# A decoder layer: the front's projections and the order of the last two steps are rearranged

## The edit

Step 0 is taken out of the loop and written out. The second batch's norm, q and v are projected there, and its k in step 1. The transposed context and its product with `U_w` stood in steps 0 and 1 in the banks of `sc`, as two transposes and two pairs of products; now they stand as one transpose in the front and five pieces in step 1, in banks 4 and 7. Batch 0's maxima use the banks of `mx` and `sc` in turn. All stacks are issued by SP (ScalarE issued batch 0's k stacks before). Step 9 and what follows it are written out in an explicit order for each engine, with other banks for the hidden products (`HIDDEN`), for the last rank product (`RANKS`), and two buffers for its copy; the output products are split in halves. On GpSimd the row buffers are filled in another order, and the low parts of `wo` and `uw` move to step 2.

```diff
         STEPS = B + 2
+        RANKS = (4, 4, 4, 6)
+        HIDDEN = (1, 0, 1, 0, 0, 1, 0, 1, 0, 0, 1, 0, 1, 0, 1, 0)
         LAST = B - 1
 
...
             weight("uw")
             sp.dma_start(cbuf[:], io["ctx"].rearrange("b s d -> s b d")).then_inc(w_in["ctx"], 16)
+            sp.wait_ge(rows_ok, 2)
+            for n in "qk":
+                for level in range(2):
+                    stack(0, n, level)
+            sp.wait_ge(rows_ok, 3)
+            for level in range(2):
+                stack(1, "q", level)
             for s in range(STEPS):
                 project, mid, late, _, _ = batches(s)
                 if late is not None:
                     place_max(late, 1)
-                if project is not None:
+                if s == 1:
+                    sp.wait_ge(rows_ok, 4)
+                    for level in range(2):
+                        stack(1, "k", level)
+                    place_max(0, 0)
+                elif project is not None and s > 1:
                     if project < 3:
-                        sp.wait_ge(rows_ok, 2 * project + 3)
+                        sp.wait_ge(rows_ok, 7)
                     else:
                         sp.wait_ge(sc_ps, HP * (project - 2))
                         clear_max(project)
                     for level in range(2):
                         stack(project, "q", level)
...
+            query_rows(0)
+            key_rows(0)
+            pool.wait_ge(const_ok, 2)
             rstd_of(0, 0, NT, 1)
             pool.wait_ge(ln_done[0], 1)
             value_buffer(0)
+            query_rows(1)
+            rstd_of(0, 1, NT, 2)
+            pool.wait_ge(ln_done[0], 2)
+            key_rows(1)
+            value_buffer(1)
             pool.memset(no_max[:].bitcast(F32), 0.0).then_inc(rows_ok, 1)
-            row_buffers(1)
-            for s in range(STEPS):
-                project, _, late, post, _ = batches(s)
+            query_rows(2)
+            key_rows(2)
+            value_buffer(2)
+            for s in range(1, STEPS - 1):
+                _, _, late, post, _ = batches(s)
                 if s + 1 < B:
...
-                dve.tensor_reduce(smax[:, c, :, :, i].rearrange("p t j -> p j t"), mx[:, :].rearrange("p (j t n) -> p j t n", j=2, t=NT), AX.X, ALU.max).then_inc(max_out, 1)
+                scored = sc if b == 0 and p % 2 else mx
+                dve.tensor_reduce(smax[:, c, :, :, i].rearrange("p t j -> p j t"), scored[:, :].rearrange("p (j t n) -> p j t n", j=2, t=NT), AX.X, ALU.max).then_inc(max_out, 1)
 
             def split_max(b, c):
...
             project_stats(0)
+            norm_apply(0, 1, xres[:, 0], xn, NT)
             weight_low("wq")
-            norm_apply(0, 0, xres[:, 0], xn, NT)
+            low_part(5, xT, xT_h, xT_l, 0)
             weight_low("wk")
-            for s in range(STEPS):
+            weight_low("wv")
+            project_stats(1)
+            dve.wait_ge(xT_ps, 1)
+            norm_apply(0, 2, xres[:, 1], xn, NT)
+            for b in range(2):
+                for c in range(NC):
+                    biased_low(b, "q", c, 5, qp, bq)
+                if b == 0:
+                    for c in range(NC):
+                        biased_low(0, "k", c, 7, kp, bk)
+                values(b, 6)
+                if b == 0:
+                    low_part(5, xT, xT_h, xT_l, 1)
+            for s in range(1, STEPS - 1):
                 project, mid, late, post, prev = batches(s)
+                if s == 1:
+                    project = None
...
                         pe.wait_ge(stacked[n][b % 3], stacks_due(n, b))
-                wait(pe, max_out, HP * b + p)
+                wait(pe, max_out, HP * b + p if b > 0 else p - 1)
                 for t in range(NT):
                     for j in range(2):
                         rows = slice(j * R, (j + 1) * R)
-                        last = pe.matmul(chunks(j)[:, t], qs[b % 3][rows, i, c, t * P:(t + 1) * P], ks[b % 3][rows, i, c],
+                        last = pe.matmul(chunks(j if b > 0 or p % 2 == 0 else 2 + j)[:, t], qs[b % 3][rows, i, c, t * P:(t + 1) * P], ks[b % 3][rows, i, c],
                                          start=True, stop=True, tile_position=(j * R, 0))
                 last.then_inc(max_ps, 1)
 
...
-                wait(pe, gel_ok, 2 * (n - 1))
                 for m, (a, b) in enumerate(TERMS):
                     for j in range(2):
                         rows, f = slice(j * R, (j + 1) * R), 2 * k + j
-                        last = pe.matmul(bank[n % 2 * 2 + j], parts_of["v1"][a][rows, f * P:(f + 1) * P], low[i % 2][b][rows],
+                        last = pe.matmul(bank[2 * HIDDEN[n] + j], parts_of["v1"][a][rows, f * P:(f + 1) * P], low[i % 2][b][rows],
...
             x_turned(0)
-            for s in range(STEPS):
+            pe.wait_ge(xT_l, 1)
+            pe.wait_ge(w_low["wq"], 1)
+            project_rows(5, "wq", xT).then_inc(ps["q"], 1)
+            pe.wait_ge(w_low["wk"], 1)
+            project_rows(7, "wk", xT).then_inc(ps["k"], 1)
+            pe.wait_ge(w_low["wv"], 1)
+            project_tokens(6, "wv", xT).then_inc(ps["v"], 1)
+            x_turned(1)
+            pe.wait_ge(low_ok["k"], NC)
+            context_turned(0, (4, 7))
+            pe.wait_ge(xT_l, 2)
+            project_rows(5, "wq", xT).then_inc(ps["q"], 1)
+            pe.wait_ge(v_ok, 1)
+            project_tokens(6, "wv", xT).then_inc(ps["v"], 1)
+            for s in range(1, STEPS - 1):
                 project, mid, late, post, prev = batches(s)
+                if s == 1:
+                    project = None
                 for p in range(HP):
                     if mid is not None:
                         max_scores(mid, p)
@@ -955,12 +1022,23 @@
                             wait(pe, v_ok, min(s, B))
                             post_xs(prev, 6)
                         if late is not None:
+                            if late == 0:
+                                pe.wait_ge(uq_relu, 2 * NC)
                             max_turned(late, 1, 7)
+                    if s == 1:
+                        if p == 0:
+                            pe.wait_ge(low_ok["q"], 2 * NC)
+                            project_rows(5, "wk", xT).then_inc(ps["k"], 1)
+                        if p in (1, 2):
+                            context_keys(0, p - 1, (4, 7))
+                        if p == 3:
+                            pe.wait_ge(uq_relu, NC)
+                            context_turned(1, (4, 7))
+                        if p in (5, 6):
+                            context_keys(1, p - 5, (4, 7))
...
```

More of the change, by code:

```diff
@@ L79, in decoder_layer @@
         minus_half, eps_sb = sb("minus_half", [P, FT]), sb("eps", [P, FT])
+        var_eps = [sb(f"var_eps{i}", [P, FT]) for i in range(3)]
         xres = sb("xres", [P, B, NT, D])
@@ L115, in decoder_layer @@
         gel = [probs[0][:, i].rearrange("p t s -> p (t s)") for i in range(4)]
-        rank2 = probs[1][:, 0].rearrange("p t s -> p (t s)")
+        rank2 = [probs[1][:, i].rearrange("p t s -> p (t s)") for i in range(2)]
         x2n = vsb[2][:].rearrange("p t h w -> p (t h w)").rearrange("p (t d) -> p t d", t=FT)
@@ L462, in ffn_rank, with ffn_out @@
                 dve.wait_ge(gel_used, NFP * (i + 1))
-                wait(dve, out_ps, 2 * i)
-                dve.tensor_copy(rank2, bank[4]).then_inc(r2_ok, 1)
-            def ffn_out(i):
+                wait(dve, out_ps, 2 * (i - 1))
+                dve.tensor_copy(rank2[i % 2], bank[RANKS[i]]).then_inc(r2_ok, 1)
+            def ffn_out(i, half, t):
                 dve.wait_ge(b2_added, i + 1)
[L468 to L471, removed]
+                dve.wait_ge(out_ps, 2 * i + half + 1)
+                y = xres[:, 2 * i + half]
+                dve.tensor_tensor(y, y, chunks(t), ALU.add).then_inc(y_ok, 1)
             project_stats(0)
+            norm_apply(0, 1, xres[:, 0], xn, NT)
             weight_low("wq")
-            norm_apply(0, 0, xres[:, 0], xn, NT)
+            low_part(5, xT, xT_h, xT_l, 0)
             weight_low("wk")
-            for s in range(STEPS):
+            weight_low("wv")
[12 more added lines that the diff above has]
+            for s in range(1, STEPS - 1):
                 project, mid, late, post, prev = batches(s)
+                if s == 1:
+                    project = None
                 for p in range(HP):
[L480 to L483, removed]
                     if p == 1 and prev is not None:
@@ L487, in _ @@
                         maximum(mid, p)
-                    if p == 0 and s + 1 < B:
+                    if p == 0 and project is not None:
+                        low_part(5, xT, xT_h, xT_l, project)
+                    if s == 1 and p == 1:
+                        for c in range(NC):
+                            biased_low(1, "k", c, 5, kp, bk)
+                    if p == (4 if s == 1 else 0) and s + 1 < B:
                         project_stats(s + 1)
@@ L519, in _ @@
```

(82 more changed lines are left out.)

258 lines of the change are left out of this document (106 added, 152 removed).

## What the kernel has to compute

```python
x = x + attn(layernorm(x), Wq, bq, Wk, bk, Wv, bv, Wo, bo)            # 16 heads, softmax(q k^T / 4) v
up = relu(layernorm(x) @ U_w.T); uq = D_param * relu(ctx @ U_w.T)
x = x + softmax(where(mask, -inf, up @ uq.T)) @ ctx                   # cross attention, 120 keys
h = gelu(layernorm(x) @ U1 @ V1 + b1)                                 # rank 64, 1024 hidden
x = x + h @ U2 @ V2 + b2
```

## Baseline

| what | value |
|---|---|
| time, median of 3 runs | 297.19 us (295.71 to 301.74) |
| the profiled execution's own time | 296.87 us |
| its span | 295.1 us |
| TensorE matmul busy | 253.1 us (86%) |
| VectorE busy | 197.4 us (67%) |
| ScalarE busy | 157.4 us (53%) |
| GpSimd busy | 85.1 us (29%) |
| DMA | 21.41 MB, mean 73 GB/s |
| chain that ended last | TensorE 65%, VectorE 18%, ScalarE 8%, issue 5%, DMA 2% |

### Profiler output for the unedited kernel

How to read it: one execution, slowest core, us unless ns; L and a number is a source line. 1 busy time by engine, 2 the same in 40 slices (tenths; PEclk the granted TensorE clock), 3 DMA queues, 4 the chain that set the end, 5 groups by cost and what they waited for, 6 DMA issues and landing times.

```text
span 295.1 us, 5409 instructions
## 1 busy us (share of the span) xinstructions
PE 253.1 (86%) x2088; PEld 178.9 (61%) x2088; DVE 197.4 (67%) x442; ACT 157.4 (53%) x263; POOL 85.1 (29%) x96
## 2 busy tenths in 40 slices
PE   0777787899899999999999999875989688979894
PEld 0665656666677878868768777643756445534442
DVE  3425648678887997988987987897399342426312
ACT  2331243566657567567557566654664751665360
POOL 7982555604024073023120020022137040004000
PEclk9998796899999999999999999999799997999999
DMA  6890269321130220320230230000000000022004
GB/s 186 178 306 16 107 198 251 110 110 49 66 111 10 107 111 8 109 109 9 109 111 7 109 111 4 0 4 2 0 2 1 2 0 1 0 73 71 0 0 142
DMA packets 17036, 21.41 MB, mean 73 GB/s; under 512 B 3427, under 2 KB 10659, under 8 KB 17011
## 3 DMA queue, kind: packets, MB, share of 16 engines
q1 hardware_dynamic: 16147, 20.15, 21.2%
q10 hardware_dynamic: 864, 0.92, 1.0%
HBM read 5.96 MB, written 2.10 MB: 27 GB/s over the span
## 4 chain that ended last, share of the span: by engine, by line
PE 65%; DVE 18%; ACT 8%; issue 5%; DMA 2%; ACTq 1%; SPq 0%; POOL 0%; DVEq 0%
PE bank L752 21%; PE bank L816 7%; PE mx L789 7%; DVE smax L382 5%; PE bank L930 5%; PE sc L803 4%; PE bank L847 2%; PE bank L758 2%; PE mx L919 2%; PE sc L840 2%; PE bank L876 2%; PE sc L919 2%; DVE stats L344 2%; DMA probs<-in_wv 2%; PE bank L940 2%
## 5 line engine op out<-in xcount | busy, mean ns | idle before, releaser
L382 DVE TENSOR_REDUCE smax<-mx 128x4 f32<-128x1024 f32 x64 | 77.9, 1216 | 14.7 <-PE mx L789 14.2
L602 ACT ACTIVATE probs<-sc 128x1024 f32<-128x1024 f32 x64 | 65.5, 1023 | 41.6 <-PE sc L803 40.8
L262 POOL TENSOR_TENSOR var_eps<-mv,eps 128x2 f32<-128x2 f32 (+1 forms) x20 | 4.0, 201 | 175.8 <-DVE mv L349 175.5
L789 PE MATMUL mx<-ks,qs 64*128 64x256 f32 x256 | 33.3, 339 | 11.5 <-DVE smax L382 11.2
L789 PEld LDWEIGHTS mx<-ks,qs 64*128 64x128 f32 x256 | 19.9, 192 | 25.7 <-DVE smax L382 14.4
L816 PE MATMUL bank<-probs,v 128*32 128x256 f32 x512 | 35.0, 392 | 0.0
L803 PE MATMUL sc<-qs,ks 64*128 64x256 f32 x256 | 27.3, 291 | 0.6 <-ACT probs L602 0.6
L803 PEld LDWEIGHTS sc<-qs,ks 64*128 64x128 f32 x256 | 20.4, 192 | 3.0 <-issue 1.4
L816 PEld LDWEIGHTS bank<-probs,v 128*32 128x32 f32 x512 | 13.6, 111 | 10.9 <-issue 2.7
L930 PE MATMUL bank<-probs,u_sb 128*64 128x512 f32 x64 | 17.6, 641 | 0.7 <-ACT probs L653 0.7
L271 POOL TENSOR_SCALAR xn<-xres,mv,rstd 128x256 f32<-128x256 f32 x14 | 17.1, 1226 | 0.7
(11 more groups left out here) (157 smaller groups left out, 618.5 us busy)
## 6 DMA issues: line engine op xcount, KB each, us to landing
qs<-q_h SPq DMA_DIRECT2D x16, 256.0 KB
ks<-k_h SPq DMA_DIRECT2D x14, 256.0 KB, 2.5
qs<-q_l SPq DMA_DIRECT2D x8, 256.0 KB
out_y<-xres SPq DMA_DIRECT2D x8, 256.0 KB, 2.2
ks<-k_l SPq DMA_DIRECT2D x7, 256.0 KB, 2.4
xres<-in_x SPq DMA_DIRECT2D x1, 1280.0 KB, 6.8
cbuf<-in_ctx SPq DMA_DIRECT2D x1, 960.0 KB, 11.5
xres<-in_x SPq DMA_DIRECT2D x3, 256.0 KB, 3.1
```

The lines of the kernel that those rows point to most:

```text
L382: dve.tensor_reduce(smax[:, c, :, :, i].rearrange("p t j -> p j t"), mx[:, :].rearrange("p (j t n) -> p j t n", j=2, t=NT), AX.X, ALU.max) ...
L602: act.activation(probs[g % 2][:, p % 2 * 2:p % 2 * 2 + 2], sc[:, :].rearrange("p (j t n) -> p j t n", j=2, t=NT), ACT.Exp, scale=SCALE).th ...
L789: last = pe.matmul(chunks(j)[:, t], qs[b % 3][rows, i, c, t * P:(t + 1) * P], ks[b % 3][rows, i, c], start=True, stop=True, tile_position= ...
```

## A guess before measuring

The prediction took TensorE to bound the steady steps (busy 22.73 of 23 us), which the change leaves alone. It summed 7 us at the front and 5 us at the end to 12 us off 297: 285 us, range 277 to 293.

## On the chip

New time over old: 0.9219, so faster.

The kernel takes 273.71 us (median of 4 runs, 271.51 to 276.63) against 297.24 us before (4 runs, 295.71 to 301.74): a ratio of 0.9219, 95% interval 0.9133 to 0.9305. The profiled execution took 273.83 us, its span is 272.0 us against 295.1. Some executions of a kernel run longer than its others (301.74 us before, 276.63 after, 286.82 and 289.43 with the old front and the new end, 277.9 with one rank buffer): the ratios and the times of the experiments leave them out, and of the trace with one rank buffer, which is of such an execution, only single waits are used.

What follows compares the result with a forecast made beforehand.

Steps and rivals of the forecast that it cites:

- 7 us at the front: Step with the first maxima, 24 to 46 us: a second bank pair and two projections moved ahead save about 7 of 22 us.
- I credit only a third, 5 us: End, from 204 us: independent matmuls put into TensorE's holes by the new order save 5 us, a third.
- about 16 us: End, from 204 us: TensorE is busy for 74.84 of 91 us, which leaves 16 us of holes.
- some 3 us that the last add and store keep: End: the part of TensorE's 16 us of holes, some 3 us, that stays for the last add and store.
- The reason given for the caution: End: several hidden products wait for the gelu just before, in the same banks, so only 5 us were credited.
- The sum: Whole kernel: 7 us at the front plus 5 us at the end, 12 us off 297.
- some 15 us of TensorE: Step with the first maxima: TensorE's some 15 us are the bound of what stays, beside about 13 us of VectorE.
- The turn-taking of matmul and maximum in one pair of banks: Step with the first maxima: one bank pair makes matmul and maximum alternate; VectorE waits 7.9 us for score matmuls.
- the gap that the context keys left: Front, while the first stacks travel: two projections moved there cost little, since the context keys leave the same gap.
- The 1 MB of extra stacks: Front: could delay the first maximum; with stalls behind gelus, not faster, 294 us (within 2% 0.17, slower 0.06).

## Afterwards

### Why the prediction was wrong: a right mechanism, an end sized at a third

The prediction was 285 us, from 7 us at the front and 5 us at the end; the kernel takes 273.71 us, below the range of 277 to 293. The direction and the two places were right.

**The main cause of the measured gain is the rewritten end (step 9 and what follows it), which fills TensorE's holes behind the last maximum of the scores.** The stage from the end of the last maximum to the end of the kernel fell from 95.84 to 81.63 us, 14.2 of the 23.1 us that the span lost. TensorE's idle time in it fell from 17.26 to 6.36 us. With the new end alone on the old front the kernel took 281.87 us (ratio to the kernel before 0.9538, 0.9436 to 0.964), and that stage 82.79 us; with the new front alone on the old end 286.51 us (0.9708, 0.9644 to 0.9771), and that stage 95.38 us.

**The step that failed is "I credit only a third, 5 us".** The forecast put 7 us on the front and, of the holes that TensorE has in the end, a third. The holes had been read rightly at about 16 us, with some 3 us that the last add and store keep (3.4 us stayed). Of the rest not a third but nearly four fifths went: 10.9 of 13.9 us. The reason given for the caution was that several hidden products wait for the gelu just before, in the same banks. Two of them do, but TensorE has rank products and turned feed-forward rows to do in between: ahead of the two hidden products that reuse the bank pair of the one just before them, it does not idle (they start at 231.61 and 247.07 us, straight behind other matmuls). Before, too, only one hole waited for a gelu, of 0.66 us.

**What made the two longest holes was the place of a few calls in other engines' programs, and for the first a shared bank too; both can be read before any run.** The longest hole before, 3.41 us, waited for VectorE's mask, which stood behind two statistics and one scaling of the feed-forward part that nothing needed yet, and TensorE had to wait for it since the masked scores and the turned attention shared a bank. With only VectorE's order put back the kernel took 277.58 us, and a wait of 1.24 us came back, with a stretch of the lower clock: some 2.8 us. The wait for the mask did not come back, since the banks stayed parted. The next hole, 2.70 us, waited for ScalarE's copy of the turned attention, which stood behind 1.28 us of table load and 1.27 us of gelus. With only that copy put back behind them the kernel took 278.38 us and the end 87.51 us, 5.9 us longer. The "ScalarE: Activation LUTs" page of the Trainium skill (section "What ACT_TABLE_LOAD costs") gives some 1283 ns for the load and some 1380 ns of drain on top; the trace agrees with the load (1.28 us) and shows no drain (the load began 0.02 us behind the copy before it, the gelu 0.01 us behind the load). The other holes, 1.68 and 1.61 us and smaller ones, were not put back one by one.

**The sum had no term for the clock.** Before, TensorE's granted clock over the end was 0.96 of full speed, after 0.99, and the same matmuls took 78.58 and 75.27 us: 3.3 us on top of the holes. Both orders that were put back brought a stretch at 0.50 of the clock with them (from 201.33 to 204.72 and from 218.61 to 225.42 us), so a filled hole was worth more than its length.

**The second rank buffer and bank were not it.** With one of each the ratio to the kernel before was 0.9226 (0.9121 to 0.933) against 0.9219 (0.9133 to 0.9305) for the whole change, and one wait of 0.85 us came back. The other banks of the end were not put back by themselves: how the 10.9 us divide between the engines' orders and these banks stays open.

**The front was sized well, for partly the wrong reason.** The forecast of 7 us stood on step 1, whose floor was put at some 15 us of TensorE: it lasts 15.70 us, with TensorE busy for 14.30, a gain of 6.30. The turn-taking of matmul and maximum in one pair of banks was named first. With one pair put back alone the kernel took 274.9 us and the step lengthened by 2.28 us only, 1.58 of it more busy time at a lower clock, and 1.01 us of it came back in the next step. Of the 6.30 us TensorE's idle time gave 3.79 (5.19 to 1.40) and its busy time 2.51 (16.81 to 14.30): all four pieces of context keys now stand between the maxima, and one piece (1.88 us) covers a maximum (1.22 us) with one pair of banks too; two projections left the step; and its clock rose from 0.84 to 1.00. Not in the sum were 2.81 us by which the first maximum starts earlier: it counted the second batch's projections as filling just the gap that the context keys left. But the first projection starts 0.69 us sooner (9.45 against 10.14 us), and the projections in the gap run from 18.17 to 21.26 us, where the keys ran from 19.82 to 23.28 us, since they first waited 1.58 us for the copied context. Another 1.62 us came in step 3: before, VectorE had the low part of the turned rows ahead of the next batch's first maximum and idled 1.76 us there for ScalarE; the change puts the maximum ahead of it (read from the timelines, not put back alone). The 1 MB of extra stacks, which the forecast named as what could delay the first maximum, did not. All these sizes come from one pair of traces; with the same code as before, the old front took 2.82 us less in the run with the new end.

**Something was given back.** Steps 7 and 8 became 0.86 and 0.96 us longer. The second is shown below; the first was not traced to its cause, it belongs to the front's half (22.44 us there with the new front and the old end, 21.60 us with the old front and the new end).

### What to carry to other kernels

When an engine that should be full has holes in a stage of mixed work, take each hole, name the instruction that ended it, and look at what stands ahead of that instruction in its own engine's program: if nothing waits for that work yet, moving one call can be worth the hole, and on TensorE the time at the lower clock behind it. Size such a change by the list of holes with their releasers, and count a hole as gone where the new order takes away what held its releaser, instead of crediting a flat share. Look also at why the engine waits at all: where two tiles share a bank, parting them can take the wait away whatever the order. The second rank buffer and bank, in contrast, were worth 0.85 us at most.

### What was not expected of the hardware

A VectorE instruction seems to wait for GpSimd. The change puts one more addition of GpSimd (L287, 1.28 us each) into step 8, at the very time at which VectorE scales two tiles (L374, 0.40 us each where no GpSimd instruction runs beside it). Both timelines after, and before:

```profile
184.25 2.55 POOL L287 TENSOR_TENSOR xres<-xres,bo_sb 128x512 f32<-128x512 f32 x2
184.32 2.63 DVE L374 TENSOR_SCALAR x1n<-x,mv,rstd 128x256 f32<-128x256 f32 x2
187.01 0.66 PE L815 MATMUL bank<-ident,x1n 128*128 128x128 f32 x4 [1.87 <-DVE x1n L374]
```

```profile
194.09 1.28 POOL L276 TENSOR_TENSOR xres<-xres,bo_sb 128x512 f32<-128x512 f32 x1
194.15 1.68 DVE L355 TENSOR_SCALAR x1n<-x,mv,rstd 128x256 f32<-128x256 f32 x2
195.89 0.66 PE L758 MATMUL bank<-ident,x1n 128*128 128x128 f32 x4 [0.93 <-DVE x1n L355]
```

Beside two additions the two scalings take 2.63 us, beside one 1.68, and TensorE's wait grows by 0.94 us: the whole loss of step 8. With the old end on the new front, where that addition is not in step 8, the scalings take 1.68 us again and the step 19.50 us. No run moved the addition alone. The "SBUF — State Buffer" page of the Trainium skill (section "SBUF: two separate sides") says that VectorE, in a two-port performance mode or with two SBUF inputs, and GpSimd lock one pair of ports against each other for a whole instruction; the trace agrees (0.40 us alone, up to 1.36 us beside a 1.28 us addition).

A hole does not always cost the lower clock. Behind the wait of 1.87 us above, the matmuls of the kernel after go on at the full level, and so they do in the run with ScalarE's copy put back behind the gelus (1.89 us): step 8 takes 20.45 and 20.46 us. With the old front and the new end, with one pair of banks for the first maxima put back, and with VectorE's order put back, the same wait (1.87, 1.89 and 1.88 us) was followed by matmuls at the lower one, the granted clock was 0.50 for 3.4 to 6.8 us, and step 8 took 22.05, 21.70 and 22.06 us, up to 2.6 us more than before (19.49). This wait, which the change itself lengthens, is the longest that TensorE has left behind the kernel's first 7 us. The clock's part therefore differs between runs of one kernel: three spans after were 269.7, 271.8 and 272.0 us at mean clocks of 0.998, 0.994 and 0.985.
